# A transformer block on eight cores: the way from the first FFN into the second attention rebuilt

## What was changed

Context products move from behind the first FFN into it, before its last two down products, in the FFN's banks. The FFN's sum is copied, turned and added in halves. One root (`rsqrt` with 12 columns) serves the rows and the context's keys. VectorE normalises batch 0's rows, ScalarE batch 1's. Batch 0 is turned into two banks, one for ScalarE's high part and one for VectorE's low part; both k products start before their low parts are there. START has k first and banks of its own; squares come before copies, and k tiles 0 and 1 are scaled out of PSUM, by four heads. v tiles 0 and 1 move to RAMP, q 2 and 3 to slot 0, the later turns and values one to two slots on. Four low weight parts move from the slots to before them.

```diff
-W0_AHEAD, W0_EARLY, W0_NEXT, W1_IN_L0 = 2, 12, 3, 5
+W0_AHEAD, W0_EARLY, W0_NEXT, W1_IN_L0, W1_IN_START = 2, 12, 3, 5, 4
...
         A_BANKS, B_BANKS, Y_BANK, X_BANK = (0, 1), (2, 3, 6), 4, 7
         G_BANKS = (5, X_BANK)
...
+        Y_TURNED = (X_BANK, 5)
+        C_BANKS = (A_BANKS[L0.units % 2], B_BANKS[(L0.units - 3) % 3])
...
-        START = [("p", "q", 0), ("p", "q", 1), ("p", "k", 0), ("p", "k", 1), ("tq", 0, 0), ("tq", 0, 2),
-                 ("p", "v", 0), ("p", "v", 1), ("p", "k", 2), ("p", "k", 3), ("tc", 0, 0), ("tk", 0, 0), ("tk", 0, 2)]
-        RAMP = [("p", "q", 2), ("p", "q", 3)]
-        BESIDE_SLOT = {0: ([], [("tq", 1, 0), ("tq", 1, 2)]),
-                       1: ([("p", "v", 2), ("p", "v", 3)], [("tk", 1, 0), ("tk", 1, 2)]),
...
+        START = [("p", "k", 0), ("p", "k", 1), ("p", "q", 0), ("p", "q", 1), ("p", "k", 2), ("p", "k", 3), ("tc", 0, 0),
+                 ("tq", 0, 0), ("tq", 0, 2), ("tk", 0, 0), ("tk", 0, 2)]
+        START_BANK = dict(zip(START, (5, 2, 6, 4, 3, 7, 1, 6, 4, 0, 5)))
+        RAMP = [("p", "v", 0), ("p", "v", 1)]
+        BESIDE_SLOT = {0: ([], [("p", "q", 2), ("p", "q", 3)]),
+                       1: ([], [("tq", 1, 0), ("tq", 1, 2)]),
+                       2: ([("tk", 1, 0)], [("tk", 1, 2)]),
+                       3: ([("p", "v", 2), ("p", "v", 3)], []),
                        4: ([], [("o", 0, 0)])}
         END = [("o", 1, 0)]
-        WORK = START + RAMP + [w for both in BESIDE_SLOT.values() for part in both for w in part] + END
+        REST = RAMP + [w for both in BESIDE_SLOT.values() for part in both for w in part] + END
+        WORK = START + REST
         QK_TILES = [w for w in WORK if w[0] == "p" and w[1] != "v"]
         V_TILES = [w for w in WORK if w[0] == "p" and w[1] == "v"]
         TQ, TK = [w for w in WORK if w[0] == "tq"], [w for w in WORK if w[0] in ("tc", "tk")]
         TURNS = [w for w in WORK if w[0] in ("tq", "tc", "tk")]
         PROJECTED = [w for w in WORK if w[0] == "p"]
+        KEPT = [w for w in QK_TILES if w not in START[:2]]
...
         def bank_of(w):
-            return bank[5 + WORK.index(w) % 2]
+            return bank[START_BANK[w] if w in START else 6 - REST.index(w) % 2]
...
         PT_BANKS = (2, 3, 7)
+        N_BANKS, L_BANKS = (7, 0), (1, 0)
...
-            rest = list(range(W1_IN_L0, L1.units))
+            rest = list(range(W1_IN_L0 + W1_IN_START, L1.units))
             pool.wait_ge(c_rq, 1)
+            pool.wait_ge(c_kc, 1)
+            pool.wait_ge(c_ss, 2)
             keys = kc32[:, :].rearrange("p (h c) -> p h c", h=H1)
             pool.tensor_tensor(keys, keys, rqb[:, 1, 0:H1].unsqueeze(2).to_broadcast([P, H1, C1]), ALU.mult)\
                 .then_inc(c_kcn, 1)
+            for u in range(W1_IN_L0, W1_IN_L0 + W1_IN_START):
+                if u == W1_IN_L0 + 1:
+                    pool.wait_ge(c_rq, 2)
+                w1_lo_part(u)
...
-            def c_context():
-                pe.wait_ge(wa_lo_made, len(WA_PIECES))
-                for to, w0 in ((bank[1], INNER), (bank[2], 2 * INNER)):
-                    for q, (xt, wt) in enumerate(((ctx_hi, wa_hi), (ctx_hi, wa_lo), (ctx_lo, wa_hi))):
-                        mm = pe.matmul(to[:, :], xt[:, :], wt[:, w0:w0 + INNER], start=(q == 0), stop=(q == 2))
-                    mm.then_inc(c_kvc, 1)
+            def c_context(n):
+                to, w0 = ((bank[C_BANKS[0]], INNER), (bank[C_BANKS[1]], 2 * INNER))[n]
+                pe.wait_ge(*((S_OF[L0.name].silu, L0.units - 1), (S_OF[L0.name].h, L0.units - 2))[n])
+                for q, (xt, wt) in enumerate(((ctx_hi, wa_hi), (ctx_hi, wa_lo), (ctx_lo, wa_hi))):
+                    mm = pe.matmul(to[:, :], xt[:, :], wt[:, w0:w0 + INNER], start=(q == 0), stop=(q == 2))
+                mm.then_inc(c_kvc, 1)
...
                 for v in range(L.units):
                     if L.down_slot(v) >= L.units:
+                        if L is L0 and v >= L.units - 2:
+                            c_context(v - L.units + 2)
                         down(v)
-                pe.wait_ge(S.y_read, 1)
-                for t in range(TILES):
-                    mm = pe.transpose(bank[X_BANK][:, t * P:(t + 1) * P], acc[:, t * P:(t + 1) * P], eye[:, :])
-                mm.then_inc(S.y_turned, 1)
+                for b in range(NB):
+                    pe.wait_ge(S.y_read, b + 1)
+                    for t in range(2):
+                        a = b * NT + t * P
+                        mm = pe.transpose(bank[Y_TURNED[b]][:, t * P:(t + 1) * P], acc[:, a:a + P], eye[:, :])
+                    mm.then_inc(S.y_turned, 1)
...
-                n, to = WORK.index(w), bank_of(w)
-                if n >= 2:
-                    pe.wait_ge(*read_of(WORK[n - 2]))
+                to = bank_of(w)
+                if w in REST:
+                    n = REST.index(w)
+                    pe.wait_ge(*(read_of(REST[n - 2]) if n >= 2 else ((c_tq, 1), (c_tk, 3))[n]))
+                else:
+                    free = {("p", "k", 0): (S_OF[L0.name].x, NB), ("p", "k", 2): (c_vc, 1), ("p", "k", 3): (c_hi, 1),
+                            ("tk", 0, 0): (c_lat, 1)}
+                    if w in free:
...
+                    if w[2] >= 2:
+                        pe.wait_ge(c_lo, 2)
                     for q, (xt, wt) in enumerate(((hi, wa_hi), (hi, wa_lo), (lo, wa_hi))):
-                        if n == 0 and q == 2:
-                            pe.wait_ge(c_lo, 1)
+                        if q == 2 and w in START[:2]:
+                            continue
                         mm = pe.matmul(to[:, :], xt, wt[:, w0:w0 + INNER], start=(q == 0), stop=(q == 2))
-                    mm.then_inc(c_proj, 1)
+                    if w not in START[:2]:
+                        mm.then_inc(c_proj, 1)
...
-                        pe.wait_ge(c_qk, QK_TILES.index(("p", "q", 2 * b + 1)) + 1)
+                        pe.wait_ge(c_qk, KEPT.index(("p", "q", 2 * b + 1)) + 1)
                     else:
-                        pe.wait_ge(c_kn, b + 1)
+                        pe.wait_ge(c_kn, 3 if b else 1 + c // 2)
...
+                elif kt > 0:
+                    pe.wait_ge(c_qk, KEPT.index(("p", "k", 1 + kt)) + 1)
...
+            def turn_rows(b):
+                pe.wait_ge((c_xn, c_xn1)[b], 1)
+                if b == 1:
+                    pe.wait_ge(c_kc, 1)
+                for to, done in ((N_BANKS[b], c_t), (L_BANKS[b], c_tl)):
+                    if done is c_t or to != N_BANKS[b]:
+                        for t in range(2):
+                            mm = pe.transpose(bank[to][:, t * P:(t + 1) * P], xn[:, 2 * b + t, :], eye[:, :])
+                        mm.then_inc(done, 1)
             def pass_c():
-                pe.wait_ge(c_xn, 1)
-                for t in range(TILES):
-                    mm = pe.transpose(bank[7][:, t * P:(t + 1) * P], xn[:, t, :], eye[:, :])
-                mm.then_inc(c_t, 1)
-                keep_clock_up(1)
+                turn_rows(0)
+                keep_clock_up(1, parts=2, to=2)
                 pe.wait_ge(c_hi, 1)
-                for w in START:
+                for w in START[:2]:
+                    c_work(w)
+                pe.wait_ge(c_lo, 1)
+                for _, _, t in START[:2]:
+                    pe.matmul(bank_of(("p", "k", t))[:, :], kv_lo[:, t * P:(t + 1) * P], wa_hi[:, INNER:2 * INNER],
+                              start=False, stop=True).then_inc(c_proj, 1)
+                turn_rows(1)
+                for w in START[2:]:
                     c_work(w)
                 c_scores(0, 0)
                 c_scores(0, 1)
-                for t in range(2):
-                    c_work(RAMP[t])
-                    c_scores(1, t)
+                c_work(RAMP[0])
+                c_scores(1, 0)
+                c_work(RAMP[1])
+                c_scores(1, 1)
...
-            c_context()
-            keep_clock_up(3)
+            keep_clock_up(4, to=1)
...
                         h_high(v)
                 if L is L0:
+                    act.wait_ge(c_kvc, 1)
+                    act.activation(sq[:, 1, :], bank[C_BANKS[0]][:, :], ACT.Square).then_inc(c_csq, 1)
                     act.activation(warm[:, :], tg[:, 0:1], ACT.Exp)
                 act.wait_ge(S.down, L.units)
-                act.copy(acc[:, :], bank[Y_BANK][:, :]).then_inc(S.y_read, 1)
-            def c_inputs():
-                act.wait_ge(c_t, 1)
-                for to, done in ((kv_hi, c_hi), (lat32, c_lat32)):
-                    act.activation(to[:, :], bank[7][:, :], ACT.Identity, scale=col("ln_l_w"),
+                for b in range(NB):
+                    part = slice(b * NT, (b + 1) * NT)
+                    act.copy(acc[:, part], bank[Y_BANK][:, part]).then_inc(S.y_read, 1)
+            def c_context_in():
+                act.copy(kc32[:, :], bank[C_BANKS[0]][:, :]).then_inc(c_kc, 1)
+                act.wait_ge(c_kvc, 2)
```

(165 more changed lines are left out.)

## The computation

```python
x = x + tanh(g_ffn[0]) * ffn0(layernorm(x))        # 4 experts of 512 hidden, top 2
lat = layernorm(layernorm(x)) * ln_l_w + ln_l_b    # the "latents": 256 rows per batch
c = layernorm(ctx) * ln_x_w + ln_x_b               # 64 context rows per batch
q = lat @ Wq                                       # 128 -> 8 heads x 64
k, v = split(concat([c, lat]) @ Wkv)
q, k = l2norm(q) * q_scale, l2norm(k) * k_scale    # over each head's 64
p = softmax(where(mask, q @ k.T * 8, -max))        # 256 x 320 per head
x = x + tanh(g_xattn[1]) * (layernorm(p @ v @ Wo) * ln_o_w + ln_o_b)
x = x + tanh(g_ffn[1]) * ffn1(layernorm(x))        # 1 shared and 8 routed experts of 341, top 4
```

## Baseline

| What | us |
|---|---|
| median of three runs (lowest 226.96, highest 245.56) | 228.79 |
| the profiled execution's own time | 228.21 |
| its span on the slowest core, by the profile | 226.4 |

### Profiler output for the unedited kernel

The page is one execution under the profiler, slowest core; times in us unless marked ns, Lnnn a source line. Parts: engine busy times, 40 slices in busy tenths (PEclk is TensorE's granted clock), DMA queues, the critical chain, the costliest instruction groups (busy, mean ns, idle before and its releaser), DMA issues.

```text
span 226.4 us, 3053 instructions; the slowest of 8 cores (223.6 to 226.4 us)
## 1 busy us (share of the span) xinstructions
PE 188.3 (83%) x929; PEld 131.2 (58%) x929; DVE 142.4 (63%) x410; ACT 129.4 (57%) x277; POOL 120.7 (53%) x129
## 2 busy tenths in 40 slices
PE   1078987999998697877968999679979999999982
PEld 1055735868885444443644575446457788888851
DVE  3537556676564284857996755787577656657541
ACT  3126717898876237869949876640146554554531
POOL 0139942897589300206959998920004856565560
PEclk9999999999999679999999999999999999999995
DMA  5999998000000000000000000000000000000001
GB/s 136 287 304 332 307 345 297 5 0 3 0 1 0 0 1 0 0 3 1 0 0 3 0 0 4 0 0 0 3 0 0 0 1 1 3 0 0 0 0 46
DMA packets 4993, 11.80 MB, mean 52 GB/s; under 512 B 497, under 2 KB 2290, under 8 KB 4850
## 3 DMA queue, kind: packets, MB, share of 16 engines
q1 hardware_dynamic: 4258, 10.07, 14.1%
q0 software_dynamic: 144, 1.18, 1.5%
q10 hardware_dynamic: 576, 0.38, 0.8%
HBM read 11.36 MB, written 0.26 MB: 51 GB/s over the span
## 4 chain that ended last, share of the span: by engine, by line
PE 55%; DVE 16%; ACT 12%; POOL 6%; issue 5%; DMA 4%; POOLq 1%; ACTq 0%; DVEq 0%
PE bank L662 20%; PE bank L671 9%; DVE sc L1314 4%; DMA first<-in_first 4%; POOL h_lo L465 3%; PE bank L794 3%; PE bank L763 3%; ACT sc L1001 2%; PE bank L778 2%; PE bank L726 2%; PE bank L734 2%; PE bank L540 2%; PE bank L704 2%; POOL sc L473 1%; PE bank L628 1%
## 5 line engine op out<-in xcount | busy, mean ns | idle before, releaser
L465 POOL TENSOR_TENSOR h_lo<-h,h_hi 128x512 fp32r<-128x512 f32 (+1 forms) x40 | 51.4, 1294 | 47.4 <-ACT h_hi L926 47.3
L452 POOL TENSOR_TENSOR w_lo<-w_raw,w_hi 128x384 fp32r<-128x384 f32 (+1 forms) x40 | 39.2, 1002 | 11.6 <-DVE g L1224 4.6
L1238 DVE TENSOR_TENSOR h<-act_t,bank 128x512 f32<-128x512 f32 (+1 forms) x38 | 26.0, 687 | 24.5 <-ACT act_t L917 24.5
L917 ACT ACTIVATE act_t<-bank 128x512 f32<-128x512 f32 (+1 forms) x40 | 23.8, 599 | 26.9 <-PE bank L662 26.8
L662 PE MATMUL bank<-xs_hi,w_hi 128*128 128x512 f32 (+1 forms) x80 | 32.1, 401 | 2.8 <-ACT act_t L917 2.3
L662 PE MATMUL bank<-xs_hi,w_lo 128*128 128x512 f32 (+1 forms) x80 | 31.5, 394 | 0.0
L662 PE MATMUL bank<-xs_lo,w_hi 128*128 128x512 f32 (+1 forms) x80 | 31.3, 395 | 0.0
L473 POOL TENSOR_TENSOR sc<-sc,small 128x320 f32<-128x320 f32 x32 | 22.3, 720 | 12.6 <-DVE small L1325 12.6
L1249 DVE TENSOR_TENSOR h<-h,bank 128x512 f32<-128x512 f32 (+1 forms) x38 | 25.8, 687 | 3.7 <-DVE h L1238 0.5
L926 ACT CAST h_hi<-h 128x512 fp32r<-128x512 f32 (+1 forms) x40 | 24.3, 615 | 4.1 <-DVE h L1238 2.2
L1001 ACT ACTIVATE sc<-sc,small,rqb 128x320 f32<-128x320 f32 x32 | 20.7, 649 | 8.6 <-DVE small L1318 8.6
(11 more groups left out here) (216 smaller groups left out, 320.2 us busy)
## 6 DMA issues: line engine op xcount, KB each, us to landing
w_raw<-in_w SPq DMA_DIRECT2D x7, 576.0 KB, 19.0
w_raw<-in_w SPq DMA_DIRECT2D x8, 384.0 KB, 8.5
sel<-in_sel POOLq DMA_DIRECT2D x1, 1152.0 KB, 11.5
wa_raw<-in_wa SPq DMA_DIRECT2D x2, 384.0 KB, 10.3
w_raw<-in_w SPq DMA_DIRECT2D x1, 573.0 KB, 23.2
x_res<-in_x SPq DMA_DIRECT2D x2, 128.0 KB, 5.5
wA<-in_wA SPq DMA_DIRECT2D x1, 256.0 KB, 3.3
wo<-in_wo SPq DMA_DIRECT2D x1, 256.0 KB, 9.7
```

The lines of the kernel that those rows point to most:

```text
L452: return pool.tensor_tensor(lo[:, at:at + width], raw[:, at:at + width], hi[:, at:at + width].bitcast(F32), ALU.subtract)
L465: pool.tensor_tensor(h_lo[0:w, u % HS_BUFS, :], h32[0:w, u % H_BUFS, :], h_hi[0:w, u % HS_BUFS, :].bitcast(F32), ALU.subtract).then_inc(S. ...
L917: act.activation(act_t[0:w, u % 2, :], bank[A_BANKS[u % 2]][0:w, :], ACT.Silu).then_inc(S.silu, 1)
L1238: ins_ = dve.tensor_tensor(h, a, b, ALU.mult)
```

## Timing with the edit

Slower: a run takes 2.3% more time than it did.

| What | before | after |
|---|---|---|
| median, us | 228.09 | 232.99 |
| ratio to before, 95% interval | | 1.023 [1.020, 1.027] |
| the profiled execution's own time, us | 228.21 | 234.65 |
| span of core 5, by the profile, us | 226.4 | 231.3 |

The changed kernel is slower by 2.3% (2.0 to 2.7% by the interval). The forecast was 224.1 us, with 8 in 10 for 221.0 to 227.5. The ratio leaves out the old kernel's slow execution of 245.56 us, which its median of 228.09 still counts.

A forecast was written before the change was run, and what follows sets the result against it. Between the first FFN's last down product and the second attention's first score, a relay was taken to bound the kernel, one engine working while others wait. -5.5 + 2.0 - 0.6 = -4.1 from 228.2 gives 224.1 us, 8 in 10 between 221.0 and 227.5.

The forecast's parts named there:

- The first score comes 5.5 us sooner: Way in, from first FFN's end to the second attention's first score: all its gains together bring that score 5.5 us sooner.
- up to the turning of the rows: Way in: context products in TensorE's waits, residual by halves, two tiles normalised first; turning gains 1.5 to 2 us.
- from there to the score: Way in: two tiles through ScalarE gives 1.3 us; squares first, k before q, scaled keys, later values 2 to 2.5.
- I count +2.0: Ramp and slot 0: moved v products and q tiles 2 and 3 with two sums cost 2.0 us.
- The rival that was named: Slot 0: added work delays batch 1's norms and keys, exponentials held, half clock; 230 us; slower by over 2% 0.05.
- The split of the last transposes gives -0.6: Very end of the kernel: splitting the last transposes (1.13 us) saves 0.6 us.
- four weight parts fewer in the slots: Attention slots: GpSimd has four weight parts fewer there, which helps a little; no separate size given.

## Afterwards

### Why the prediction was wrong

**The outcome.** The change makes the kernel 2.3% slower (232.99 against 228.09 us), and not faster, because batch 1's keys are turned too late. The attention runs in eight slots, one for each pair of heads of each batch, and slots 4 to 7 are batch 1's. The change put the turning of its keys from beside slot 1 to slot 2, behind slot 1's value products, with ScalarE reading the turned pieces last in each slot. Slot 4's scores need those keys, and slot 2 took 10.4 us instead of 5.6. With the turning put back beside slot 1 (and ScalarE reading the pieces ahead of and between slot 3's exponentials), and nothing else changed, the kernel took 228.44 us, level with the old one, and slot 2 took 4.9. That is 4.6 us of the 8.9 by which the forecast of 224.1 was missed. In that kernel slot 1 still took 4.5 us and slot 3 1.7 us more than in the old one, which ate the gain of the way in. With the other moved pieces put back too the medians were 227.5 and 227.8 us; which piece makes which part of that rest wasn't taken apart.

**"The first score comes 5.5 us sooner": right.** It came 17.3 us behind GpSimd's last low part in the first FFN (the zero of all times below) instead of 23.0, so 5.7 sooner. The terms were 2.4 us up to the turning of the rows (forecast 1.5 to 2) and 3.3 from there to the score (forecast 3.3 to 3.8). One thing wasn't foreseen, and part of the gain is luck in that: the clock stayed at 1.00 where it had been at half, so four fillers took 3.60 us where three had taken 3.49, and none was late. On the two cores where the old half clock was short the gain was 4.7.

**"I count +2.0" for what comes back in the slots: wrong, and this is the step that failed.** Slots 0 to 3 gave back 12.5 us on the core that was read (1.4 with a first dip of the clock in the ramp, which four of the eight cores had, then 3.7, 4.8 and 2.6 on slots 1 to 3). The +2.0 went by the busy times of moved work: two v products in the ramp, two sums next to a busy VectorE. It looked at where q tiles 2 and 3 and the v tiles went, and left out the piece with the longest line behind it. From q tiles 2 and 3 a chain runs over squares, sums, norms, scaled keys, turning and ScalarE's read to slot 4's scores. In the old kernel its keys were scaled 42.0 us behind the last low part and slot 4's scores started at 45.9. In the new one the keys were scaled at 40.0, and the scores started only at 48.3: 3.9 us of relay had become 8.3. That is in the diff as one line of the placement list, and in ScalarE's loop as one moved call, and it wasn't priced. Nor did the 5.7 us reach the keys in the first place: with q tiles 2 and 3 beside slot 0 the keys were scaled only 2.0 us sooner than in the old kernel. At the end of slot 1, before the late turning cost anything, 0.6 us of the lead was left.

**Nor was the slack that the moved work had filled.** In the old slot 1 the products of v tiles 2 and 3 (1.4 us) stood where VectorE does batch 1's norms, and TensorE waited 1.8 us. With those products moved to slot 3 and slot 0 over sooner, it waited 4.79 us. Moving the norms behind the masks made the wait 7.53 us in the next slot (235.71 us in all). With q tiles 2 and 3 back in the ramp the norms started 3 us earlier, and the wait was 5.19 us (234.32 us in all); but there the keys were scaled at 38.8, no sooner than on the cores of the changed kernel whose clock hadn't dipped in the ramp (38.7). So neither the norms' place nor their earlier start helped, and what earlier keys would bring in this order of work stays open.

**The rival that was named was half right, and given too little.** The strongest way to the other side was said to be that batch 1's norms and keys are delayed, ScalarE's longer queue holds the exponentials, and idle stretches at half clock bring it to 230 us; "slower by over 2%" was given 0.05. That is near to what happened. TensorE was busy 2.6 of 8 us and then ran at 1.2 GHz for about 12 us on all eight cores. But batch 1's norms started 36.2 us behind the last low part in both kernels, and its keys were scaled 2.0 us earlier in the new one; what came later than before was the keys' turning. The Trainium skill, page "TensorE: Matmul & The Clock Gate", section "Part 1: The HAM clock gate", says that the array's clock is set by how busy TensorE has lately been, and gives 1.2 GHz for its idle and 2.4 GHz for its busy state; the trace agrees (four score matmuls took 1.44 us at a granted 0.50, and 0.81 at 1.00). But the clock multiplies the loss, it doesn't make it. With fillers in the 4.79 us the clock held there on all cores, slot 1 shrank by 2.0 us, and the kernel still took 234.96 us, as the clock fell one slot later on seven of eight cores. On the one core that kept it, slots 1 to 3 still took 7 us more than in the old kernel. So of the 11 us that slots 1 to 3 gave back, half clock was about 4 and the order of work about 7.

**"The split of the last transposes gives -0.6": right.** The last stretch took 62.7 us instead of 63.5.

**"... four weight parts fewer in the slots, which helps a little": not seen.** They shortened none of slots 4 to 7 (20.6 us, before 20.5). In slot 1 the way from batch 1's norms to the scaled keys took 3.8 us instead of 5.8, as GpSimd stood idle there from 110.6 us on; but with the same four parts moved and the old places it took 5.8 again, so that is a matter of when GpSimd works, not of how many parts it has.

What the faster way in is worth by itself shows in the kernel in which all pieces and ScalarE's order were put back as they had been: 227.82 us by the median, 0.994 of the old kernel, but the two cores that kept the full clock all through the slots reached the second FFN 3.6 us sooner than in the old kernel, 4.4 us with the 0.8 of the last stretch, near the 4.1 that were forecast for the change as it was. Its fastest execution of ten took 224.7 us. TensorE waited 3.2 to 3.4 us ahead of the keys' turning on all eight cores of the profiled execution; why six of them lost the clock in slot 1 and two kept it isn't settled.

### What to carry to other kernels

Where work is moved from a ramp into a pipeline, don't add up its busy time: take each moved piece, follow it to the instruction that needs it, and count every engine handed over to in between. Here two reads by ScalarE, a turning and the scores, each waiting for the one before, came 8.3 us behind the scaled keys where it had been 3.9. A piece that seems to do little, such as a turning, may be the last link of that chain, and work that is moved away may have been what filled another engine's wait. If all cores must finish, a gap that drops TensorE's clock on some of them costs as if it did on all. Fillers in the longest gap held the clock there and lost it in the next one, so look at what follows before you add them.

### What the runs showed of the hardware

Small steps of VectorE took as long as the GpSimd instruction beside them. With q tiles 2 and 3 back in the ramp the first of the norms' steps (32 columns per row) ran beside GpSimd's divisions and low weight parts. First the steps on VectorE, then the GpSimd group that ends at 111.17:

```profile
110.30 0.92 DVE L1140 SCALAR_TENSOR_TENSOR rqb<-rqb 128x32 f32<-128x32 f32 x1
111.25 0.19 DVE L1141 SCALAR_TENSOR_TENSOR rqb<-rqb 128x32 f32<-128x32 f32 x1
...
109.23 1.94 POOL L460 TENSOR_TENSOR w_lo<-w_raw,w_hi 128x384 fp32r<-128x384 f32 x2
```

A step of the same shape took 0.92 us beside it and 0.19 us once it was over. Four such steps (0.72, 0.66, 0.92 and 0.92 us) are why the norms, started 3 us earlier in that kernel, ended only a little earlier; in the changed kernel one step of nine was slow (0.66). The Trainium skill, page "SBUF — State Buffer", section "SBUF: two separate sides", calls this an exclusive lock on a port pair that VectorE and GpSimd share, held for the whole instruction, and not a split of bandwidth. It names for it VectorE instructions in a 2-port mode, and those with two inputs in SBUF against a GpSimd instruction that reads SBUF. The trace agrees for the step shown, which ended 0.05 us behind GpSimd's second instruction. So GpSimd's work beside a chain of short VectorE steps isn't free: here each of the two steps of 0.92 us ended only when a GpSimd instruction of 0.97 us had ended.

The clock also fell at quite short waits, and not on every core that had them. In the kernel with fillers TensorE's longest wait in slot 2 was 1.83 us on core 5, and the clock was granted at 0.50 from 119.3 us on; on core 0 of the same execution the wait was 1.82 us, and the clock stayed at 1.00. With all pieces and ScalarE's order put back, TensorE came out of a wait of 3.18 us ahead of the keys' turning at 0.50 on core 5 and at 1.00 on core 6. The kernel before the change had a wait of 1.82 us in slot 1 and kept 1.00 on all eight cores. Cores that run the same program on the same chip differ by this, with spans from 220.2 to 226.1 us in one execution; what decides which of them lose the clock isn't shown.
